# Two local-attention stages: query blocks of 64 packed two to a unit, the maxima subtracted by VectorE, one exponential for a unit

## The chip, the cores and the metric

The program runs on the 8 NeuronCores of one Trainium2 chip. Every core computes one batch element (512 rows of 128 features) through all eight stages with its own copy of all weights; no data passes between cores. The metric is the device time in microseconds of the slowest core. Each core has five engines with a queue of instructions each: TensorE (PE, with weight loads shown as PEld), VectorE (DVE), ScalarE (ACT), GpSimd (POOL), and SyncE (SP), which here only issues the weight transfers.

## The reference

The model is a chain of eight blocks, each wrapped as `x = x + layernorm(block(layernorm(x)))`. The change touches blocks two and four, `L0_ffn` (6 layers, 16 heads, window 32) and `L1_ffn` (2 layers, 8 heads, window 64). Both are stacks of local-attention layers with a gated MLP:

```python
qkv = h @ wqkv                         # h: token-shifted x; q, k, v per head of 64
q = l2norm(q) * qs; k = l2norm(k) * ksc
q, k = rotary_xpos(q, k)
sim = einsum('bhwid,bhwjd->bhwij', bq * 8, bk)      # bk: this window and the one before
mask = (i < j) | (i > j + WINDOW) | (j == -1)
sim = where(mask, -finfo.max, sim)
attn = softmax(sim, axis=-1)
out = einsum('bhwij,bhwjd->bhwid', attn, bv)
x = x + out @ wo
h = layernorm(shift(x)) @ w1 + b1; a, g = split(h)
x = x + (a * gelu(g)) @ w2 + b2
```

A query sees itself and the WINDOW keys before it. So a block of n consecutive queries needs n + WINDOW keys.

## The kernel before, in words

The program is written by hand for each engine: every stage gives one function per engine, each engine runs its instructions in program order, and a counting semaphore per engine and stage (`Results`) carries the waits. No scheduler reorders anything. So an instruction that waits holds back all that stands behind it on its engine.

Both stages are one function, `local_layers`. A layer is worked in two chunks of 256 rows (two tiles of 128 rows), so `l0ffn` has 12 chunks and `l1ffn` has 4. Chunk i+1's front part is woven into chunk i's back part, and chunk i-1's MLP into chunk i's front part.

One chunk consists of these pieces (the names are those of the code, lines are of the kernel before):

- `turn_input` (L1113) turns the 256 rows, `keep_input` on ScalarE (L813) and `rest_of_input` on VectorE (L961) split them into an upper and a lower part.
- `project` (L1119) makes q or k of one tile, four times (u = 0 to 3) in a chunk. ScalarE squares it (`square`, L821), VectorE sums the squares (`norms`, L971) and rotates (`rotate`, L984 and L990), ScalarE takes the root (`root`, L827), VectorE the reciprocal (`over_length`, L999), GpSimd adds and scales (L780, L787), PE turns it (`turn_unit`, L1155) and ScalarE keeps it (`keep_turned`, L835).
- `project_values` (L1119 too) makes v in pieces of 512 columns, each in three passes. All pieces go through one PSUM bank, bank 7: a piece waits until VectorE has copied the one before (`keep_values`, L1015).
- The attention runs in units of 8 heads by a block of queries. `scores` adds the mask (L1170) and q by k (L1174) in one of two pairs of PSUM banks; `maximum` (L1004) takes the row maxima, negated; `exponent` (L844) makes the 8 exponentials of a unit, one for each head with its own bias; `sums` (L1008, L1010); GpSimd scales (L796); `turn_probs` (L1184); `keep_probs` (L851); `weigh_values` (L1201); `keep_out` (L857).
- Then `mix_heads` (L1210), `add_attention` (L1020), `shift_tokens` (L1219), the norm, `gate_and_up` (L1236), gelu (L875), `hidden` (L1042), `down` (L1247), `add_mlp` (L1048).

Before, a block has QT = 128 - WINDOW queries and 128 keys. In `l0ffn` that is 96 queries; 256 rows make blocks of 96, 96 and 64, and with two groups of 8 heads NU = 6 units in a chunk. v is laid out in one block of 128 keys for each query block: PIECES = 6. In `l1ffn` a block has 64 queries, NU = 4 and PIECES = 4. A unit's probabilities stand on 96 (64) partitions by 8 x 128 elements. `AHEAD` and `FEW` place the next chunk's front part among the units: from step AHEAD (5 of 6) on, PE projects the next chunk's q and k between the turns and products of the last units, and `step_of` gives each of the first steps one piece of v.

`pr` and `va` are filled with zeros once before each stage (L774, L775); the first work of PE and VectorE in the stage waits for all fills (`PADS`).

Of the kernel before, what the change touches and what calls it, by code (L numbers as in the profile page):

```python
# [2477 lines left out]
```

## Time and profile before

| | |
|---|---|
| three runs | 1350.52 us median (1342.96 to 1351.89) |
| the profiled execution | 1343.27 us; span 1341.5 us on the slowest core, core 0 (1321.5 to 1341.5) |
| granted TensorE clock, core 0, mean | 0.906 |
| busy over the span | PE 80%, PEld 60%, DVE 68%, ACT 53%, POOL 49% |
| 230 to 280 us, inside `l0ffn`, busy of 50 us | PE 44.19, DVE 39.05, ACT 38.22, POOL 38.30; clock 1.00 |
| 870 to 1040 us, `l1ffn`, busy of 170 us | PE 132.33, DVE 104.01, ACT 95.47, POOL 75.54; clock 0.84 |

`l0ffn` runs from about 135 to 770 us, `l1ffn` from about 862 to 1048 us; together they are 60% of the span. A chunk of `l0ffn` takes 49.65 us: its first maximum starts at 220.78 us in one and at 270.43 us in the next. A chunk of `l1ffn` takes 40.7 us.

A row of a timeline gives the start, the time from the first start to the last end of the merged instructions, the engine, the line, the operation with what it writes and reads, the shape and the count, and in brackets how long the engine stood idle before and what ended that. PE rows overlap: a matmul's end lies after the start of the next, so what a group costs PE is read from start to start. A matmul of fp32 operands leaves two records, a transposition one.

### The profile page before, as it was taken

To read this page: it belongs to the slowest core of one execution; us is meant where nothing else is said; L and a number is where in the kernel's file an instruction comes from. 1 tells how busy PE (TensorE), PEld (TensorE's weight loads), DVE (VectorE), ACT (ScalarE), POOL (GpSimd) and SP (SyncE) were. 2 spreads that over 40 slices of the span, in tenths; PEclk is the share of its full clock that TensorE was granted. 3 is DMA by queue.
4 is the path that set the end of the run, shared out by engine and by line. 5 is a ranking of instruction groups with operands and counts; after the bars stand their busy time and mean duration, and the time that the engine had idled before them with its cause. 6 is when DMAs were issued, how large, how long until landed. Compare 5 with 4: busy or idle time off the path is not lost. (4 is left out here: it accounts for less than half of the span.)

```text
span 1341.5 us, 21207 instructions; the slowest of 8 cores (1321.5 to 1341.5 us)
## 1 busy us (share of the span) xinstructions
PE 1069.0 (80%) x8001; PEld 804.9 (60%) x8001; DVE 908.5 (68%) x1779; ACT 710.8 (53%) x1716; POOL 650.9 (49%) x450
## 2 busy tenths in 40 slices
PE   6996388898899898899899779678887885875842
PEld 4774256666667667667666546546665664653632
DVE  3664477877877877787787264365665467679867
ACT  3442267777777687687676346355556350221221
POOL 1440656946936936946855135443642041738000
PEclk8898589999999999999999789868889897887975
DMA  6001100100110100100000040100000300000000
GB/s 208 1 2 36 49 1 1 50 33 1 50 33 1 50 33 1 50 33 1 1 2 1 0 135 1 62 1 1 1 1 1 138 0 0 18 1 0 0 1 8
DMA packets 4612, 34.00 MB, mean 25 GB/s; under 512 B 416, under 2 KB 1440, under 8 KB 2080
## 3 DMA queue, kind: packets, MB, share of 16 engines
q1 hardware_dynamic: 4512, 32.64, 7.1%
q8 instruction: 65, 1.06, 0.3%
q14 instruction: 35, 0.29, 0.1%
HBM read 32.38 MB, written 0.26 MB: 24 GB/s over the span
## 5 line engine op out<-in xcount | busy, mean ns | idle before, releaser
L796 POOL TENSOR_TENSOR l0ffn_pr<-l0ffn_pr,l0ffn_rec 96x1024 f32<-96x1024 f32 x72 | 136.5, 1896 | 181.7 <-DVE l0ffn_rec L1010 181.7
L844 ACT ACTIVATE l0ffn_pr<-ps,l0ffn_negmax 96x128 f32<-96x128 f32 x576 | 155.1, 379 | 34.5 <-DVE l0ffn_negmax L1004 33.9
L1119 PE MATMUL ps<-l0ffn_wqkv_upper,l0ffn_hT 128*128 128x512 f32 (+1 forms) x336 | 118.6, 435 | 36.7 <-DVE l0ffn_r L990 13.9
L780 POOL TENSOR_TENSOR l0ffn_rq<-l0ffn_rq,l0ffn_r 128x1024 f32<-128x1024 f32 x48 | 114.9, 2393 | 22.5 <-DVE l0ffn_r L990 22.5
L1004 DVE TENSOR_REDUCE l0ffn_negmax<-ps 96x8 f32<-96x1024 f32 x72 | 86.5, 1202 | 13.2 <-PE ps L1174 11.9
L1008 DVE TENSOR_REDUCE l0ffn_sm<-l0ffn_pr 96x8 f32<-96x1024 f32 x72 | 87.0, 1209 | 9.4 <-ACT l0ffn_pr L844 9.0
L787 POOL TENSOR_TENSOR l0ffn_rq<-l0ffn_rq,l0ffn_rn 128x1024 f32<-128x1024 f32 x48 | 91.4, 1904 | 3.8
L1119 PEld LDWEIGHTS ps<-l0ffn_wqkv_upper,l0ffn_hT 128*128 128x128 f32 (+1 forms) x336 | 54.7, 190 | 58.5 <-issue 25.3
L1174 PEld LDWEIGHTS ps<-l0ffn_kT,l0ffn_qT 64*96 64x96 f32 (+1 forms) x1152 | 60.7, 152 | 31.3 <-issue 31.3
L1184 PE MATMUL ps<-ident,l0ffn_pr 128*128 128x128 f32 x576 | 78.6, 280 | 0.0
L1174 PE MATMUL ps<-l0ffn_kT,l0ffn_qT 64*96 64x128 f32 (+1 forms) x1152 | 75.7, 271 | 0.0
L851 ACT ACTIVATE l0ffn_pT<-ps 128x768 f32<-128x768 f32 x72 | 59.0, 819 | 26.6 <-PE ps L1184 26.1
L1201 PE MATMUL ps<-l0ffn_pT,l0ffn_va 128*64 128x96 f32 x1152 | 64.8, 255 | 8.0 <-ACT l0ffn_aoT L857 7.3
L1201 PEld LDWEIGHTS ps<-l0ffn_pT,l0ffn_va 128*64 128x64 f32 x1152 | 51.4, 139 | 32.2 <-ACT l0ffn_aoT L857 15.1
L1184 PEld LDWEIGHTS ps<-ident,l0ffn_pr 128*128 128x128 f32 x576 | 64.6, 142 | 9.2 <-issue 0.2
L1119 PE MATMUL ps<-l0ffn_wqkv_lower,l0ffn_hT 128*128 128x512 f32 (+1 forms) x168 | 67.7, 403 | 0.0
L283 PE MATMUL ps<-ones,ident 128*128 128x128 f32 x288 | 46.4, 337 | 23.9 <-DVE bn_st L230 23.9
L1015 DVE COPY l0ffn_va<-ps 128x512 f32<-128x512 f32 (+1 forms) x72 | 48.5, 674 | 24.1 <-PE ps L1119 24.1
L821 ACT ACTIVATE l0ffn_squares<-ps 128x512 f32<-128x512 f32 x96 | 52.8, 613 | 20.6 <-PE ps L1119 20.6
L990 DVE TENSOR_TENSOR l0ffn_r<-ps,l0ffn_tables_scaled 128x512 f32<-128x512 f32 x96 | 61.3, 679 | 0.0
L971 DVE TENSOR_REDUCE l0ffn_n_or_least<-l0ffn_squares 128x16 f32<-128x1024 f32 x48 | 56.6, 1180 | 6.5 <-ACT l0ffn_squares L821 6.5
L283 PEld LDWEIGHTS ps<-ones,ident 128*128 128x128 f32 x288 | 45.1, 251 | 25.0 <-issue 25.0
(465 smaller groups left out, 2752.3 us busy)
## 6 DMA issues: line engine op xcount, KB each, us to landing
weights<-in_l0ffn_qkv SPq DMA_DIRECT2D x6, 1600.0 KB, 7.2
weights<-in_l0ffn_rest SPq DMA_DIRECT2D x6, 1049.0 KB, 4.9
weights<-in_l2ffn SPq DMA_DIRECT2D x1, 2288.0 KB, 10.6
weights<-in_l3attn SPq DMA_DIRECT2D x1, 2209.0 KB, 15.5
weights<-in_l2attn SPq DMA_DIRECT2D x1, 1990.0 KB, 10.8
weights<-in_l0attn SPq DMA_DIRECT2D x1, 1712.0 KB, 10.2
weights<-in_l1ffn_qkv SPq DMA_DIRECT2D x2, 832.0 KB, 12.4
weights<-in_l1ffn_rest SPq DMA_DIRECT2D x2, 793.0 KB, 14.7
```

What stands on the lines that cost most here:

```text
L283: nc.tensor.matmul(C.ps[:, 0, 0:P], C.ident[:, :], C.ones[:, :], start=True, stop=True)
L780: nc.gpsimd.tensor_tensor(rq[:, u], rq[:, u], r2[:, u % 2], ALU.add).then_inc(*G(i, "rot", u))
L787: nc.gpsimd.tensor_tensor(v, v, rn[:, u % 2, :].unsqueeze(2).to_broadcast([P, H, E]), ALU.mult).then_inc(*G(i, "unit", u))
L796: nc.gpsimd.tensor_tensor(pr[0:QT, n % 4], pr[0:QT, n % 4], rec[0:QT, n % 4, :].unsqueeze(2).to_broadcast([QT, 8, P]), ALU.mult).then_inc( ...
L844: nc.scalar.activation(pr[0:QT, n % 4, h, :], ps[0:QT, 2 * (n % 2) + h // 4, o:o + P], ACT.Exp, bias=nm[0:QT, n % 4, h:h + 1]).then_inc(*A ...
L990: last = nc.vector.tensor_tensor(dst[:, :, a:a + E // 2], banks[:, :, b:b + E // 2], sn[:, a:a + E // 2].unsqueeze(1).to_broadcast([P, H, ...
L1004: nc.vector.tensor_reduce(nm[0:QT, n % 4, :], s, AX, ALU.max, negate=True).then_inc(*V(i, "negmax", n))
L1008: nc.vector.tensor_reduce(sm[0:QT, n % 4, :], pr[0:QT, n % 4], AX, ALU.add).then_inc(*V(i, "sum", n))
L1119: product = nc.tensor.matmul(out, hT[:, part, at:at + n], w[:, col:col + 512], start=(k == 0), stop=(k == 2))
L1174: product = nc.tensor.matmul(ps[0:nq[j], 2 * (n % 2) + h % 2, o:o + nk[j]], qT[r:r + E, c, QT * j:QT * j + nq[j]], kT[r:r + E, c, at:at + ...
L1184: product = nc.tensor.transpose(ps[:, 4 + h // 4, h % 4 * P:(h % 4 + 1) * P], pr[:, n % 4, h, :], C.ident[:, :])
L1201: product = nc.tensor.matmul(ps[r:r + 64, 6, c:c + QT], va[:, j, v:v + E], pT[:, n % 2, h % 2 * 4 + h // 2, :], start=True, stop=True)
```

## The change

The block of queries becomes BQ = 64 in both stages, and a unit holds two of them: the queries of one 128-row tile, block 0 on partitions 0 to 63 and block 1 on 64 to 127, each against its own 64 + WINDOW keys (NK = 96 in `l0ffn`, 128 in `l1ffn`). NU falls from 6 to 4 and from 4 to 2. A unit then has 16 products of q by k (64 queries by NK keys) in place of 8, and 16 products with v in place of 8. v has one block of NK keys for each 64 queries: PIECES becomes 2 NU, 8 in `l0ffn` (6 before) and 4 in `l1ffn`.

`maximum` no longer negates; a second VectorE instruction subtracts the maxima and writes the scores from PSUM to `pr`. `exponent` is one in-place instruction over the whole unit, with no bias. `scores` of unit n waits for the subtraction of unit n-2, before for its last exponential. The fills of `va` and `pr` are dropped. `AHEAD` and `FEW` are gone; the order of the chunk's second half is written out anew on PE, ScalarE and GpSimd.

```diff
-    QT = P - WIN
+    NK = BQ + WIN
...
-    W = -(-TC // QT)
+    NB = TC // BQ
     U = 2 * CT
-    NU = W * HG
+    NU = CT * HG
     CHUNKS = NC * DEPTH
 
-    AHEAD = max(NU - 1, 4)
-
-    PIECES = W * INNER // 512
-    step_of = [min(m + 1, AHEAD - 1) for m in range(PIECES)]
-
-    FEW = NU // 2 - 1
+    PIECES = 2 * NU
+    step_of = [min(m // 2, NU - 2) + 1 for m in range(PIECES)]
...
-        nc.gpsimd.memset(va[:, :, :], 0.0).then_inc(pads, 1)
-        nc.gpsimd.memset(pr[:, :, :, :], 0.0).then_inc(pads, 1)
...
         def exponent(i, n):
 
-            eng.wait_ge(*V.at(i, "negmax", n))
-            if n >= 4:
-                eng.wait_ge(*PE.at(i, "pT", n - 4))
-            for h in range(8):
-                o = h % 4 * P
-                nc.scalar.activation(pr[0:QT, n % 4, h, :], ps[0:QT, 2 * (n % 2) + h // 4, o:o + P], ACT.Exp,
-                                     bias=nm[0:QT, n % 4, h:h + 1]).then_inc(*A(i, "exp", n, h))
+            eng.wait_ge(*V.at(i, "centred", n))
+            nc.scalar.activation(pr[:, n % 4], pr[:, n % 4], ACT.Exp).then_inc(*A(i, "exp", n))
...
+            turns = following and (i + 1) % NC == 0
+            for n in range(1, NU):
+                if n == 3:
+                    keep_probs(i, 0)
+                exponent(i, n)
+                if turns and n in (1, 2):
+                    upper_part((i + 1) // NC, n - 1)
...
+            if NU > 2:
+                keep_probs(i, 1)
+            if following:
+                keep_input(i + 1)
+            if turns:
+                upper_part((i + 1) // NC, 2)
+            if following:
+                square(i + 1, 0)
+            if NU > 2:
+                keep_out(i, 0)
+            keep_probs(i, NU - 2)
+            if NU > 2:
+                keep_out(i, 1)
+            if following:
+                square(i + 1, 1)
+            keep_probs(i, NU - 1)
+            if following:
+                root(i + 1, 0)
+            keep_out(i, NU - 2)
+            if following:
+                root(i + 1, 1)
+                square(i + 1, 2)
+            keep_out(i, NU - 1)
+            if following:
+                square(i + 1, 3)
...
         def maximum(i, n):
-            s = ps[0:QT, 2 * (n % 2):2 * (n % 2) + 2, :].rearrange("p b (h n) -> p (b h) n", n=P)
             eng.wait_ge(*PE.at(i, "S", n))
-            nc.vector.tensor_reduce(nm[0:QT, n % 4, :], s, AX, ALU.max, negate=True).then_inc(*V(i, "negmax", n))
+            nc.vector.tensor_reduce(mx[:, n % 4, :].rearrange("p (b h) -> p b h", b=2), score(n), AX,
+                                    ALU.max).then_inc(*V(i, "max", n))
+            eng.wait_ge(*V.last())
+            if n >= 4:
+                eng.wait_ge(*PE.at(i, "pT", n - 4))
+            most = mx[:, n % 4, :].rearrange("p (b h) -> p b h", b=2).unsqueeze(3).to_broadcast([P, 2, 4, NK])
+            nc.vector.tensor_tensor(pr[:, n % 4].rearrange("p (b h) k -> p b h k", b=2), score(n), most,
+                                    ALU.subtract).then_inc(*V(i, "centred", n))
...
-            for h in range(8):
-                r, c, o = h % 2 * E, 4 * g + h // 2, h // 2 * P
-                product = nc.tensor.matmul(ps[0:nq[j], 2 * (n % 2) + h % 2, o:o + nk[j]],
-                                           qT[r:r + E, c, QT * j:QT * j + nq[j]],
-                                           kT[r:r + E, c, at:at + nk[j]],
-                                           start=False, stop=True, skip_group_check=True)
+            for h in range(0, 8, 2):
+                for b in (0, BQ):
+                    for k in range(2):
+                        r, c = k * E, 4 * g + h // 2
+                        product = nc.tensor.matmul(score(n)[b:b + BQ, k, h // 2, :],
+                                                   qT[r:r + E, c, t * P + b:t * P + b + BQ],
+                                                   kT[r:r + E, c, at + b:at + b + NK],
+                                                   start=False, stop=True, skip_group_check=True)
...
+            if attn and HG == 2:
+                scores(i, 1)
             if attn:
+                turn_unit(i, 3)
+            if attn and HG == 1:
                 scores(i, 1)
...
+            for n in range(1, NU):
+                if n >= 2:
                     scores(i, n)
...
+                project_values(i, pieces[0])
+                if n == 3:
+                    turn_probs(i, 0)
+                project_values(i, pieces[1])
                 for m in pieces[2:]:
                     project_values(i, m)
```

The pieces of v on VectorE, in the second half of the chunk. Names: `l0ffn_va` is a piece of v copied out of bank 7, `l0ffn_sm` and `l0ffn_rec` the sums and reciprocals of a unit. Before:

```order
L1004 TENSOR_REDUCE l0ffn_negmax<-ps 96x8 [waits l0ffn_pe_done]
L1015 COPY l0ffn_va<-ps 128x512 [waits l0ffn_pe_done]
L1008 TENSOR_REDUCE l0ffn_sm<-l0ffn_pr 96x8 [waits l0ffn_act_done]
L1010 RECIPROCAL l0ffn_rec<-l0ffn_sm 96x8 [waits l0ffn_dve_done]
L1015 COPY l0ffn_va<-ps 96x512 [waits l0ffn_pe_done] x2
L961 TENSOR_TENSOR l0ffn_hT<-ps,l0ffn_hT 64x256 [waits l0ffn_act_done]
```

After, from the third unit's maximum on:

```order
L1011 TENSOR_REDUCE l0ffn_max<-ps 128x8 [waits l0ffn_pe_done]
L1017 TENSOR_TENSOR l0ffn_pr<-ps,l0ffn_max 128x768 [waits l0ffn_dve_done]
L1029 COPY l0ffn_va<-ps 96x512 [waits l0ffn_pe_done]
L1022 TENSOR_REDUCE l0ffn_sm<-l0ffn_pr 128x8 [waits l0ffn_act_done]
L1024 RECIPROCAL l0ffn_rec<-l0ffn_sm 128x8 [waits l0ffn_dve_done]
L1029 COPY l0ffn_va<-ps 96x512 [waits l0ffn_pe_done] x3
L969 TENSOR_TENSOR l0ffn_hT<-ps,l0ffn_hT 64x256 [waits l0ffn_act_done]
L969 TENSOR_TENSOR l0ffn_hT<-ps,l0ffn_hT 64x256
L1022 TENSOR_REDUCE l0ffn_sm<-l0ffn_pr 128x8 [waits l0ffn_act_done]
```

Before, every unit's step has one copy and the last two stand together; after, the steps have two, two and four, three of the last four in a row, and the next chunk's input (`l0ffn_hT`) comes behind them.

ScalarE at the joint of two chunks that are in different layers (`l0ffn_norm` is the root of a length, which needs another function table than the exponential; `l0ffn_pT` is `keep_probs`). Before:

```order
L851 ACTIVATE l0ffn_pT<-ps 128x768 [waits l0ffn_pe_done]
L813 ACTIVATE l0ffn_hT<-ps 64x256 [waits l0ffn_pe_done] x2
L844 ACTIVATE l0ffn_pr<-ps,l0ffn_negmax 96x128 [waits l0ffn_pe_done,l0ffn_dve_done]
...
L857 ACTIVATE l0ffn_aoT<-ps 128x4x96 [waits l0ffn_pe_done]
L851 ACTIVATE l0ffn_pT<-ps 128x768 [waits l0ffn_pe_done]
L827 ACT_TABLE_LOAD
L827 ACTIVATE l0ffn_norm<-l0ffn_n 128x16 [waits l0ffn_dve_done]
```

After:

```order
L849 ACTIVATE l0ffn_pT<-ps 96x1024 [waits l0ffn_pe_done]
L816 ACTIVATE l0ffn_hT<-ps 64x256 [waits l0ffn_pe_done] x2
...
L855 ACTIVATE l0ffn_aoT<-ps 128x4x128 [waits l0ffn_pe_done]
L824 ACTIVATE l0ffn_squares<-ps 128x512 [waits l0ffn_pe_done]
L824 ACTIVATE l0ffn_squares<-ps 128x512
L849 ACTIVATE l0ffn_pT<-ps 96x1024 [waits l0ffn_pe_done]
L830 ACT_TABLE_LOAD
L830 ACTIVATE l0ffn_norm<-l0ffn_n 128x16 [waits l0ffn_dve_done]
```

Before, the table load stands behind `keep_probs` of the fifth of six units, and one more `keep_probs` comes after it; after, it stands behind `keep_probs` of the last unit.

## Rows read from the trace of the kernel before

**Rows 1.** Groups by form: busy us, mean ns of one, idle before.
```profile
L844 ACT ACTIVATE l0ffn_pr<-ps,l0ffn_negmax 96x128 f32<-96x128 f32 x576 | 155.1, 379 | 34.5 <-DVE l0ffn_negmax L1004 33.9
L1008 DVE TENSOR_REDUCE l0ffn_sm<-l0ffn_pr 96x8 f32<-96x1024 f32 x72 | 87.0, 1209 | 9.4 <-ACT l0ffn_pr L844 9.0
L1004 DVE TENSOR_REDUCE l0ffn_negmax<-ps 96x8 f32<-96x1024 f32 x72 | 86.5, 1202 | 13.2 <-PE ps L1174 11.9
L835 ACT ACTIVATE l0ffn_kT<-ps 128x1024 f32<-128x1024 f32 x24 | 24.8, 1034 | 16.3 <-PE ps L1155 16.3
```

**Rows 2.** Timeline, all engines, second half of a chunk of `l0ffn`.
```profile
236.05 0.59 PE L1170 MATMUL ps<-l0ffn_mask,ident_bf 128*128 128x512 bf16 x2
236.58 0.88 PE L1174 MATMUL ps<-l0ffn_kT,l0ffn_qT 64*64 64x96 f32 x16
...
239.33 0.68 DVE L1015 COPY l0ffn_va<-ps 128x512 f32<-128x512 f32 x1
...
240.15 0.67 PE L1119 MATMUL ps<-l0ffn_wqkv_upper,l0ffn_hT 128*96 128x512 f32 x2 [0.92 <-DVE l0ffn_va L1015]
...
240.98 0.88 PE L1201 MATMUL ps<-l0ffn_pT,l0ffn_va 128*64 128x96 f32 x16
...
241.79 1.09 PE L1184 MATMUL ps<-ident,l0ffn_pr 128*128 128x128 f32 x8
...
242.92 0.81 ACT L851 ACTIVATE l0ffn_pT<-ps 128x768 f32<-128x768 f32 x1 [0.43 <-PE ps L1184]
...
243.84 0.78 ACT L813 ACTIVATE l0ffn_hT<-ps 64x256 fp32r<-64x256 f32 x2
...
244.65 0.88 DVE L961 TENSOR_TENSOR l0ffn_hT<-ps,l0ffn_hT 64x256 fp32r<-64x256 f32 x2 [0.35 <-ACT l0ffn_hT L813]
...
245.63 0.70 PE L1119 MATMUL ps<-l0ffn_wqkv_upper,l0ffn_hT 128*128 128x512 f32 x2 [0.59 <-POOL l0ffn_pr L796]
```

**Rows 3.** Timeline of PE, from `scores` of unit 1 to the next `shift_tokens`.
```profile
225.22 0.59 PE L1170 MATMUL ps<-l0ffn_mask,ident_bf 128*128 128x512 bf16 x2
...
227.72 1.50 PE L1247 MATMUL ps<-weights,l0ffn_hid 128*128 128x128 f32 x12
228.98 0.71 PE L1119 MATMUL ps<-l0ffn_wqkv_upper,l0ffn_hT 128*128 128x512 f32 x2
...
267.54 0.49 PE L1219 MATMUL ps<-l0ffn_yb,ident 128*128 128x128 f32 x2 [1.01 <-DVE l0ffn_yb L1020]
```

**Rows 4.** Timeline of ACT, the table load ahead of the roots.
```profile
254.18 1.28 ACT L827 ACT_TABLE_LOAD   x1
255.47 0.22 ACT L827 ACTIVATE l0ffn_norm<-l0ffn_n 128x16 f32<-128x16 f32 x1
```

**Rows 5.** Timeline of DVE, norm and rotation of one u.
```profile
258.54 1.16 DVE L971 TENSOR_REDUCE l0ffn_n_or_least<-l0ffn_squares 128x16 f32<-128x1024 f32 x1
...
259.83 1.21 DVE L984 TENSOR_TENSOR l0ffn_rq<-ps,l0ffn_tables_scaled 128x1024 f32<-128x1024 f32 x1
260.97 1.28 DVE L990 TENSOR_TENSOR l0ffn_r<-ps,l0ffn_tables_scaled 128x512 f32<-128x512 f32 x2
```

**Rows 6.** Timeline of PE in `l1attn` and `l1ffn`: products in column tiles.
```profile
801.21 1.07 PE L1467 MATMUL ps<-l1attn_pT,l1attn_va 128*32 128x128 f32 x16
...
911.09 0.69 PE L1201 MATMUL ps<-l1ffn_pT,l1ffn_va 128*64 128x64 f32 x16
```

**Rows 7.** Timeline of PE and windows: one gap, the clock after it, `l0ffn`'s clock.
```profile
907.08 1.02 PE L1119 MATMUL ps<-l1ffn_wqkv_upper,l1ffn_hT 128*128 128x512 f32 x2 [2.10 <-DVE l1ffn_hT L961]
...
909.00:911.00 2.00, 2.00 (x20) 1.80 (x16) 1.75 (x4) 0.54 (x2) 1.42 (x1) 0.58 0.00 0
230.00:280.00 50.00, 44.19 (x392) 33.87 (x392) 39.05 (x63) 38.22 (x92) 38.30 (x23) 1.00 0.10 34
```

**Rows 8.** Timeline of POOL, the fills ahead of `l0ffn` and `l1ffn`.
```profile
142.31 3.52 POOL L775 MEMSET l0ffn_pr<- 128x4096 f32 x1
...
868.55 3.52 POOL L775 MEMSET l1ffn_pr<- 128x4096 f32 x1
```

More of the change, by code:

```diff
@@ L90 @@
                ("rows", 4 * D), ("mask", 2 * 2 * 2 * P), ("cw", D), ("wo", D), ("w1", 4 * P), ("w2", 4 * D)),
-    "l0ffn": (("tables", 4 * NT * 64), ("mask", 2 * 4 * P), ("shift", 2 * P)),
+    "l0ffn": (("tables", 4 * NT * 64), ("mask", 2 * 4 * (BQ + WIN0)), ("shift", 2 * P)),
     "l1attn": (("cols", 4), ("headmask", 8), ("wq", D), ("wk", D), ("wv", 8 * D), ("bv", 8 * D)),
-    "l1ffn": (("tables", 4 * NT * 64), ("mask", 2 * 4 * P), ("shift", 2 * P)),
+    "l1ffn": (("tables", 4 * NT * 64), ("mask", 2 * 4 * (BQ + WIN1)), ("shift", 2 * P)),
     "l2attn": (("w_in", 4 * P), ("conv_w", 2 * 4), ("cols", 2 * 2), ("w_dt", 2 * 2 * P), ("w_b", 2 * 64),
@@ L736, in loaded, with score, piece @@
         return C.loaded[f"{name}_{pack}"], 16
+    def score(n):
+        pair = 2 * (n % 2)
+        return ps[:, pair:pair + 2, 0:4 * NK].rearrange("p b (h n) -> p b h n", n=NK)
     def tile(i, t):
         return i % NC * CT + t
+    def piece(m):
+        n, b = divmod(m, 2)
+        return n // HG * 2 + b, n % HG
     def tiles(i):
@@ L1138, in project_values @@
         def project_values(i, m):
-            j, hf = divmod(m, halves)
+            j, hf = piece(m)
             have_split(i // NC, 2)
@@ L1195, in weigh_values @@
                 eng.wait_ge(*V.at(i - 1, "y"))
-            if n == max(0, AHEAD - 4) and i + 1 < CHUNKS:
+            if n == 0 and i + 1 < CHUNKS:
                 eng.wait_ge(*V.at(i + 1, "hT", 1))
-            for h in range(8):
-                r, c, v = h % 2 * 64, h // 2 * QT, (8 * g + h) * E
-                product = nc.tensor.matmul(ps[r:r + 64, 6, c:c + QT], va[:, j, v:v + E],
-                                           pT[:, n % 2, h % 2 * 4 + h // 2, :], start=True, stop=True)
+            for b in range(2):
+                for h in range(8):
+                    r, o, v = h % 2 * 64, h // 2 * P + b * BQ, (8 * g + h) * E
+                    product = nc.tensor.matmul(ps[r:r + 64, 6, o:o + BQ], va[0:NK, 2 * t + b, v:v + E],
+                                               pT[0:NK, n % 2, h % 2 * 4 + h // 2, b * BQ:(b + 1) * BQ],
+                                               start=True, stop=True)
             product.then_inc(*PE(i, "O", n))
@@ L1284, in pe @@
             following = i + 1 < CHUNKS
[L1285 to L1286 removed]
+            for n in range(1, NU):
+                if n >= 2:
                     scores(i, n)
[L1288 to L1291 removed]
                 pieces = [m for m in range(PIECES) if step_of[m] == n]
[L1293 to L1308 removed]
+                project_values(i, pieces[0])
+                if n == 3:
+                    turn_probs(i, 0)
+                project_values(i, pieces[1])
                 for m in pieces[2:]:
                     project_values(i, m)
[L1311 to L1313 removed]
+            if NU > 2:
+                turn_probs(i, 1)
+            if following:
+                turn_input(i + 1)
+                project(i + 1, 0)
+            if NU > 2:
+                weigh_values(i, 0)
+            turn_probs(i, NU - 2)
+            if NU > 2:
+                weigh_values(i, 1)
+            if following:
+                project(i + 1, 1)
+            weigh_values(i, NU - 2)
+            turn_probs(i, NU - 1)
+            if following:
+                project(i + 1, 2)
+            weigh_values(i, NU - 1)
+            if following:
                 project(i + 1, 3)
```

127 lines of the change are left out of this document (37 added, 90 removed).

## Prediction

> **What bounds the kernel now.** I read the page's busy shares first, then the windows by stage, then the timelines of single chunks. Over the whole span no engine is full, so the shares do not name a bound. In `l0ffn`, 635 of the 1341.5 us, PE is busy 44.19 of 50 us at clock 1.00 and VectorE 39.05 [rows 7]. That is close to full, but a chunk's 49.65 us is longer than either engine's work. It is a chain that runs through all engines in program order, with PE or VectorE working in nearly every link. The reader should look for two things in the timelines. One is what a single-buffered bank costs: PE stood 0.92 us before a piece of v until the copy of the piece before it had ended [rows 2]. The other is where a chunk closes: `shift_tokens` waits for VectorE's `add_attention`, which stands behind the last rotation [rows 3]. From `scores` of unit 1 to that point the chunk before takes 267.54 - 225.22 = 42.3 us [rows 3], and what follows, up to `scores` of unit 1 again, is hardly touched: `scores` of unit 0 grows by 0.4 us beside VectorE's norm, on which PE waits anyway. So I compare this stretch.
>
> **What each operation costs.** ScalarE loses 576 exponentials of 379 ns, 155.1 us in `l0ffn` [rows 1], and gets 48 instructions of 768 elements of about 0.81 us, the copy of that shape [rows 2]: 116 us less. GpSimd's scaling and the copies shrink with the number of units. ScalarE and GpSimd waited for others in this stretch, so none of this is on the path by itself. VectorE's maximum and sum of 1024 elements take 1202 and 1209 ns [rows 1]; for 768 elements they lie between 0.75 of that, 0.90, and the same, 1.20; I take 0.94, near the proportional end. The subtraction reads PSUM with a broadcast operand like the rotation, 1.21 us for 1024 [rows 5], again 0.94 of 0.90 to 1.20. Per chunk VectorE has 4 x (0.94 + 0.94 + 0.94) = 11.3 in place of 6 x 2.41 = 14.5 us, but two copies more of 0.68.
>
> On PE the mask is 384 columns in place of 512; a pair took 236.58 - 236.05 = 0.53 [rows 2], now 0.40. A group of 16 records of 96 columns costs 0.81 from start to start (240.98 to 241.79 [rows 2]), and the scores of 64 by 64 by 96 last as long, 0.88 to their last end [rows 2]. A unit has 32 such records now: 1.6, with the mask 2.0. Products with v have 64 columns: 0.69 for 16 to the last end [rows 6], some 0.61 to the next start, so 1.22 for 32. A piece of v is 0.83 (240.15 to 240.98 [rows 2]), a projection twice that less overlap, 1.6. Eight transpositions are 0.87, and `keep_probs` started 1.13 after them [rows 2]. Per chunk PE does 4 x 2.0 of scores (9.0 before), two groups of transpositions less (-1.7), two pieces of v more (+1.7), and as much with v (4.9): 1.0 us less of some 43.
>
> How many tiles of the array run at once is the open price. Sixteen records of 128 columns in four column tiles took 1.07 us [rows 6], no faster per column than two tiles, so I take two. The bounds are 0.8 and 1.6 us for 32 records. The Trainium skill, "TensorEngine Tiling (Array Packing)", section Tiling Modes, counts four independent 64 by 64 tiles; by it the scores would cost 0.8, and the sum would be 26 us lower.
>
> **The chain after, link by link**, from `scores` of unit 1, in us, with hand-overs of 0.10 to 0.16 as they stand between the rows (240.01 to 240.15, 244.62 to 244.65, 245.53 to 245.63 [rows 2]):
>
> First part, to the turn of unit 1. Scores 2.0, `turn_unit` 0.87, `down` 1.26 (227.72 to 228.98 [rows 3]), piece 0 0.83: 4.96. Piece 1 stands ahead of `scores` of unit 2 and waits for the copy: 0.98 + 0.83, then 2.0: 8.8. Piece 2 is free. Piece 3 waits for copy 2, which stands on VectorE behind maximum and subtraction of unit 2: 0.12 + 1.88 + 0.65 + 0.14 + 0.83: 12.4; PE is idle 1.9 of it. Scores of unit 3 2.0, then piece 4 and the turn of unit 0 beside maximum and subtraction 2.0, copy 4 and hand-over 0.79, piece 5 0.83: 18.0. Pieces 6 and 7 each wait for a copy: 2 x 1.81; turn of unit 1 0.87: 22.5. The steps are fewer, but each piece of v now costs a round trip.
>
> Second part, to the next chunk's projection. On ScalarE `keep_probs` of unit 1 stands ahead of `keep_input`: 0.26 + 1.03 [rows 1] + 0.78, then VectorE 0.88 and hand-overs 0.13 [rows 2]: 3.1, at 25.6. PE has only `turn_input` to do, and is idle 2.85 where it was idle 0.59 [rows 2].
>
> Third part, PE alone: project 1.6, weigh 1.22, turn 0.87, weigh 1.22, project 1.6, weigh 1.22, turn 0.87: 8.6, at 34.2.
>
> Fourth part: the roots. `keep_probs` of the last unit, then the table load 1.28 [rows 4], root and reciprocal 0.4: 0.26 + 1.03 + 1.28 + 0.4 = 3.0, at 37.2. VectorE's second rotation waits for it, and the last projection for that rotation, so PE idles again, about 2.7 us. Before, the load lay behind the fifth of six units. The load ended at 255.46 and the root started at 255.47 [rows 4]. The Trainium skill, "ScalarE: Activation LUTs", What ACT_TABLE_LOAD costs, adds a drain of about 1380 ns to each switch; by it the sum would be 11 x 1.38 = 15 us higher. This trace does not agree, 0.01 us stands there.
>
> Fifth part, VectorE: one u takes 260.97 + 1.28 - 258.54 = 3.7 [rows 5], less its norm 2.4. Rotation 1, then u 2 and 3, two reciprocals, `add_attention`: 2.4 + 7.4 + 0.2 + 0.5 = 10.5, at 47.9.
>
> So the stretch grows by 47.9 - 42.3 = 5.6 us.
>
> **The clock.** After PE's gap of 2.10 us, ended at 907.08, the next two products took 1.02 us where 0.70 is usual, and the window from 909 to 911 has 0.58 [rows 7]. If the fall came with those products and the low level is 0.50, full clock returned at about 910.7, so 3.4 us stood at the lower level, 1.2 in place of 2.4 GHz, and PE lost 1.7 us of work. `l0ffn`, with gaps near 1 us, stood at 1.00 [rows 7]. After the change two gaps of each chunk are longer than 2.1 us, and behind both PE is the link that counts: the third part, and projection, `turn_unit` and the root behind them. I take 1.7 for each; bounds 0 and 3.4. Together 5.6 + 3.4 = 9.0 us for each joint of two chunks.
>
> **The sum.** 11 joints x 9.0 = +99. The fills: 3.52 for `pr` [rows 8] and, by its 3072 of 4096 elements, 2.6 for `va`; all waited for them: -6.1. Last chunk: no joint, 0. In `l1ffn` the fills give -3.5 - 1.8 = -5.3 [rows 8]; per chunk two units of 3.6 us of VectorE stand where four of 2.4 stood, but all four pieces of v run in one row, and `scores` of unit 1 now waits for `keep_turned`, behind gelu, table load and an exponential. I reckon this as no change of the chain, one gap of about 3 us more in each of four chunks (4 x 1.7), 1.7 for the one joint where the projection waits for GpSimd's second split, and 2.6 in the last chunk: +11.1, net +5.8, between -7 and +13. Total 1343.3 + 99 - 6.1 + 5.8 = **1442 us**. It is made against the profiled execution, 1343.27 us; the runs' median, 1350.52, is 0.5% higher, inside my range.
>
> **The rivals.** *Load decides, not the chain* (faster). If PE reached each piece of v later than its copy ended, the round trips would vanish and the period would fall by PE's 1.0 us of saved work: -11, in `l1ffn` two groups of transpositions less in each of four chunks, -7, fills -11.4: 1314 us. It decides when other PE work of at least 0.98 us stands between two pieces. For it: PE is the fullest engine, and the wait at a piece was 0.92 us where it showed [rows 2]. Against it: the order now puts pieces 5, 6 and 7 in a row. Chance 0.08.
>
> *The clock holds*: as computed without the 3.4 us and the 4 x 1.7: 1442 - 37 - 7 = 1398. For it: a gap's effect hangs on what PE did around it, and I have one row. Chance 0.20.
>
> *Four tiles at once*: 0.8 less for three units' scores on the chain, 11 x 2.4 = 26: 1416; with the clock holding too 1372. The page on tiling named above speaks for it, the 1.07 us of four column tiles against. Chance 0.13.
>
> *A third drop*: the 1.9 us idle before piece 3 also lowers the clock, +1.7 x 11: 1461. Chance 0.13.
>
> *Half covered*: joints cost 1 us or so, the fills pay for it, no measurable change, 1343 to 1355. Chance 0.06. The forecast itself 0.40.
>
> That the exponential stays eight instructions is excluded by the instruction lists; the unit really is one.
>
> **The range.** 1385 to 1475 leaves out the faster and the unchanged case, the double one at 1372, and a lower clock that lasts twice as long. A measurement tells 1% from no change here. Faster by over 1%: 0.08; within: 0.06; slower: 0.86.
>
> **What would show it.** Right: in `l0ffn` a period of 57 to 60 us; PE idle before `project` 0 on `l0ffn_hT` for nearly 3 us and before `project` 3 on the rotation; copies of `l0ffn_va` each waiting for PE, PE for them; `over_length` waiting for ScalarE; clock 0.85 to 0.93 in place of 1.00; VectorE and ScalarE less busy. Wrong: a period below 50 us; PE over 90% busy; 32 score records in 0.8 us; the table load ahead of the last `keep_probs`. My sum fails if the gaps are shorter because PE is late elsewhere, or if the subtraction costs 1.2 us.

## The result, and the profile after

The change makes the kernel slower. Its first four runs: 1431.25 us median (1413.98 to 1442.87), ratio 1.052, 95% interval 1.033 to 1.071. Two of them, the profiled one among them, were disturbed by a lower clock on one die; so the kernel was run again beside the experiments: **1414.28 us** median of 4 (1413.38 to 1416.8) against 1342.86 for the kernel before, ratio **1.053 (1.049 to 1.057)**. Rows and comparisons of "the change" below are of that second profile, on core 0 unless said (span 1407.8 us; before 1341.5).

The page of the change, its slowest core:

```profile
span 1415.0 us, 21344 instructions; the slowest of 8 cores (1390.3 to 1415.0 us)
PE 1047.3 (74%) x8521; PEld 782.7 (55%) x8521; DVE 881.8 (62%) x1763; ACT 564.0 (40%) x1004; POOL 561.2 (40%) x414
PEclk9997789889899998998897988977789898788975
```

The clock row of the kernel before, in the same 40 slices:

```profile
PEclk8898589999999999999999789868889897887975
```

Every engine has less to do or as much, and each is idle for longer: ScalarE fell by 147 us, GpSimd by 90, VectorE by 27, and the span grew. The clock row has lost its unbroken nines of `l0ffn`. The groups by form (busy, mean ns | idle before) answer to [rows 1]:

```profile
L1185 PE MATMUL ps<-l0ffn_kT,l0ffn_qT 64*64 64x96 f32 x1536 | 49.9, 276 | 0.0
L1017 DVE TENSOR_TENSOR l0ffn_pr<-ps,l0ffn_max 128x768 f32<-128x768 f32 x48 | 45.9, 957 | 1.7
L1011 DVE TENSOR_REDUCE l0ffn_max<-ps 128x8 f32<-128x768 f32 x48 | 45.9, 955 | 24.3 <-PE ps L1185 24.3
L1022 DVE TENSOR_REDUCE l0ffn_sm<-l0ffn_pr 128x8 f32<-128x768 f32 x48 | 45.2, 942 | 0.3
L843 ACT ACTIVATE l0ffn_pr<-l0ffn_pr 128x768 f32<-128x768 f32 x48 | 40.2, 838 | 53.7 <-DVE l0ffn_pr L1017 53.5
```

PE's timeline in the second half of one chunk, to the next `shift_tokens`, shows where a chunk waits:

```profile
456.43 0.89 PE L1185 MATMUL ps<-l0ffn_kT,l0ffn_qT 64*64 64x96 f32 x32
457.25 0.70 PE L1129 MATMUL ps<-l0ffn_wqkv_upper,l0ffn_hT 128*96 128x512 f32 x2
...
460.08 0.68 PE L1129 MATMUL ps<-l0ffn_wqkv_upper,l0ffn_hT 128*96 128x512 f32 x2 [1.89 <-DVE l0ffn_va L1029]
...
461.26 1.26 PE L1185 MATMUL ps<-l0ffn_kT,l0ffn_qT 64*64 64x96 f32 x32
462.45 1.17 PE L1129 MATMUL ps<-l0ffn_wqkv_upper,l0ffn_hT 128*96 128x512 f32 x2
...
467.04 0.68 PE L1129 MATMUL ps<-l0ffn_wqkv_upper,l0ffn_hT 128*96 128x512 f32 x2 [0.87 <-DVE l0ffn_va L1029]
...
473.34 0.71 PE L1129 MATMUL ps<-l0ffn_wqkv_upper,l0ffn_hT 128*128 128x512 f32 x2 [2.52 <-POOL l0ffn_tables_scaled L767]
...
485.37 1.15 PE L1213 MATMUL ps<-l0ffn_pT,l0ffn_va 96*64 96x64 f32 x32 [1.83 <-ACT l0ffn_norm L830]
487.44 0.70 PE L1129 MATMUL ps<-l0ffn_wqkv_upper,l0ffn_hT 128*128 128x512 f32 x2 [0.92 <-DVE l0ffn_r L998]
...
495.50 0.49 PE L1232 MATMUL ps<-l0ffn_yb,ident 128*128 128x128 f32 x2 [1.11 <-DVE l0ffn_yb L1033]
```

A unit's 32 records take 0.82 us from start to start (456.43 to 457.25). Before the fourth piece of v PE stands 1.89, before the first projection 2.52, before the last products with v 1.83, before the last projection 0.92. At 461.26 the same 32 records take 1.19 to the next start (462.45): the clock has fallen behind the first of these gaps, from 1.00 between 459 and 461 us to 0.50 between 463 and 465.

For the gap of 2.52 the row names GpSimd's tables, and those of the next chunk name nothing ("issue"). What ends last before 473.34 is VectorE's half of the input, at 473.24:

```profile
472.36 0.88 DVE L969 TENSOR_TENSOR l0ffn_hT<-ps,l0ffn_hT 64x256 fp32r<-64x256 f32 x2 [1.91 <-ACT l0ffn_hT L816]
```

One period of `l0ffn`, from a `shift_tokens` to the next, was 49.0 or 49.6 us before. Now it is between 52.8 and 58.2 us on one core, though the chunks hold the same instructions and nearly the same waits; the granted clock tells them apart (length, PE, PEld, DVE, ACT, POOL busy, clock):

```profile
442.74:495.50 52.76, 40.45 (x443) 31.01 (x443) 37.37 (x63) 28.33 (x43) 32.05 (x21) 0.97 0.10 32
669.25:727.38 58.13, 45.50 (x442) 34.46 (x442) 37.38 (x63) 28.00 (x43) 32.87 (x22) 0.85 0.00 1
```

**Where the 66.3 us of core 0 lie.** To the first `shift_tokens` of `l0ffn` -2.6; ten periods of 56.88 in place of 49.32, +75.6; the last period -3.7; from there to the first `shift_tokens` of `l1ffn` -6.2; its three periods +3.7; all behind it -0.6. On cores 0, 1, 3, 5 and 7 the ten periods have a mean of 55.8 us (55.1 to 56.9) at a mean clock of 0.90; over all eight cores it is 55.9 (54.8 to 56.9). The fills are gone: PE's idle time before the first turn of the stages was 12.80 and 10.44 us, now 6.53 and 6.79. The first two rows are of the kernel before:

```profile
146.23 0.66 PE L1113 MATMUL ps<-ident,y 128*128 128x128 f32 x2 [12.80 <-POOL l0ffn_hid L776]
872.47 0.66 PE L1113 MATMUL ps<-ident,y 128*128 128x128 f32 x2 [10.44 <-POOL l1ffn_hid L776]
```
```profile
138.34 0.66 PE L1123 MATMUL ps<-ident,y 128*128 128x128 f32 x2 [6.53 <-POOL l0ffn_hid L779]
934.61 0.66 PE L1123 MATMUL ps<-ident,y 128*128 128x128 f32 x2 [6.79 <-POOL l1ffn_hid L779]
```

### The profile page after: what moved, and what is told of

The parts are those of the page before. It is cut to its first block and busy times, and to the rows that moved or that the text cites. A ratio compares the mean times of both kernels' runs of the same rounds, so it can differ in the third digit from the quotient of the medians.

```text
span 1439.6 us, 21327 instructions; the slowest of 8 cores (1394.0 to 1439.6 us)
## 1 busy us (share of the span) xinstructions
PE 1082.2 (75%) x8504; PEld 814.9 (57%) x8521; DVE 883.2 (61%) x1763; ACT 565.2 (39%) x1004; POOL 559.0 (39%) x414
## 5 line engine op out<-in xcount | busy, mean ns | idle before, releaser
L1129 PE MATMUL ps<-l0ffn_wqkv_upper,l0ffn_hT 128*96 128x512 f32 (+1 forms) x384 | 157.8, 499 | 102.7 <-DVE l0ffn_va L1029 60.8
L799 POOL TENSOR_TENSOR l0ffn_pr<-l0ffn_pr,l0ffn_rec 128x768 f32<-128x768 f32 x48 | 70.6, 1470 | 277.1 <-DVE l0ffn_rec L1024 277.1
L1129 PEld LDWEIGHTS ps<-l0ffn_wqkv_upper,l0ffn_hT 128*96 128x96 f32 (+1 forms) x384 | 70.2, 216 | 145.2 <-issue 100.3
L783 POOL TENSOR_TENSOR l0ffn_rq<-l0ffn_rq,l0ffn_r 128x1024 f32<-128x1024 f32 x48 | 114.5, 2385 | 53.3 <-DVE l0ffn_r L998 53.3
L1029 DVE COPY l0ffn_va<-ps 96x512 f32<-96x512 f32 x96 | 65.7, 684 | 42.0 <-PE ps L1129 39.3
L979 DVE TENSOR_REDUCE l0ffn_n_or_least<-l0ffn_squares 128x16 f32<-128x1024 f32 x48 | 57.1, 1190 | 52.4 <-ACT l0ffn_squares L824 52.4
L1213 PE MATMUL ps<-l0ffn_pT,l0ffn_va 96*64 96x64 f32 x1536 | 68.3, 256 | 21.4 <-ACT l0ffn_norm L830 18.9
L1213 PEld LDWEIGHTS ps<-l0ffn_pT,l0ffn_va 96*64 96x64 f32 x1536 | 61.3, 167 | 39.7 <-ACT l0ffn_norm L830 23.6
L1164 PE MATMUL ps<-ident,l0ffn_rq 128*128 128x128 f32 x384 | 62.4, 317 | 3.2 <-POOL l0ffn_rq L790 2.0
L1195 PE MATMUL ps<-ident,l0ffn_pr 128*96 128x128 f32 x384 | 64.7, 325 | 0.0
L284 PE MATMUL ps<-ones,ident 128*128 128x128 f32 x288 | 45.6, 334 | 23.9 <-DVE bn_st L231 23.9
L1164 PEld LDWEIGHTS ps<-ident,l0ffn_rq 128*128 128x128 f32 x384 | 54.3, 165 | 8.7 <-POOL l0ffn_rq L790 3.6
L992 DVE TENSOR_TENSOR l0ffn_rq<-ps,l0ffn_tables_scaled 128x1024 f32<-128x1024 f32 x48 | 57.7, 1203 | 0.4
```

The source lines that it names most:

```text
L284: nc.tensor.matmul(C.ps[:, 0, 0:P], C.ident[:, :], C.ones[:, :], start=True, stop=True)
L783: nc.gpsimd.tensor_tensor(rq[:, u], rq[:, u], r2[:, u % 2], ALU.add).then_inc(*G(i, "rot", u))
L799: nc.gpsimd.tensor_tensor(pr[:, n % 4], pr[:, n % 4], rec[:, n % 4, :].unsqueeze(2).to_broadcast([P, 8, NK]), ALU.mult).then_inc(*G(i, "pr ...
L979: nc.vector.tensor_reduce(n2_or_least[:, x, :, 0], sq[:, x, :].rearrange("p (h e) -> p h e", h=H), AX, ALU.add).then_inc(*V(i, "n2sum", u))
L992: nc.vector.tensor_tensor(dst, banks, cs.unsqueeze(1).to_broadcast([P, H, E]), ALU.mult).then_inc(*V(i, "cos", u))
L1029: nc.vector.tensor_copy(va[0:NK, j, hf * 512:(hf + 1) * 512], C.bank(7, NK)).then_inc(*V(i, "va", m))
```

## Experiments

All ratios are to the kernel before, timed on the same chip. "Period" is the mean of ten periods of `l0ffn` on core 0, "clock" the granted one over these ten. Gains are differences of ratios to the change (1.053), times 1342 us.

| kernel | median us | ratio (95%) | period | clock |
|---|---|---|---|---|
| the change, again | 1414.28 | 1.053 (1.049 to 1.057) | 56.9 (five cores 55.8) | 0.88 (0.90) |
| roots early | 1375.23 | 1.026 (1.024 to 1.028) | 53.3 | 0.93 |
| input early | 1368.31 | 1.021 (1.015 to 1.026) | 52.4 | 0.92 |
| two banks for v | 1361.79 | 1.016 (1.012 to 1.021) | 52.9 | 0.89 |
| all three | 1272.6 | 0.950 (0.947 to 0.953) | 45.1 | 1.00 |
| scores by block | 1433.06 | 1.069 (1.063 to 1.074) | 57.4 | 0.89 |
| before + subtraction | 1418.67 | 1.055 (1.050 to 1.060) | 54.6 | 0.97 |
| waits filled | 1385.26 | 1.032 (1.028 to 1.037) | 53.3 | 0.96 |
| change, 8 exponentials | 1378.68 | 1.026 (1.022 to 1.031) | 53.2 | 0.92 |
| all three, 8 exponentials | 1264.42 | 0.944 (0.937 to 0.950) | 44.0 | 1.00 |
| all three, `l1ffn` too | 1264.84 | 0.941 (0.937 to 0.946) | 45.1 | 1.00 |
| the last two together | 1248.56 | **0.926 (0.918 to 0.935)** | 44.0 | 1.00 |

**The change again.**

> The changed kernel as it is, once more, beside the experiments of this call: a ratio of 1.045 to 1.06 to the kernel before, l0ffn's period 53 to 57 us, and the same waits of TensorE: 1.89 before the fourth piece of v, 2.31 to 2.52 before the first projection, 1.83 before the last products with v. If the later stages took longer in the profile of the change for a reason of the change, they do so here too (theory: they do not; 304 us from the last shift_tokens of l1ffn to the end in the kernel before, 311 in that profile).

As expected; the stretch behind `l1ffn` took 303.7 us on core 0 (304.3 before).

**Roots early.** On ScalarE:

```diff
-            keep_probs(i, NU - 1)
             if following:
                 root(i + 1, 0)
             keep_out(i, NU - 2)
+            keep_probs(i, NU - 1)
```

> The changed kernel with one thing moved on ScalarE, in both stages: the table load with the first root and the copy of the third unit's output (of the first unit's in l1ffn) stand ahead of the last copy of turned probabilities instead of behind it. Chain theory: the 1.83 us that TensorE stands before the last products with v (2.51 us in l1ffn) goes, and the fall of the clock behind it in most chunks: 1.8 to 3.5 us for each of 11 joints, 20 to 38 us, and 5 to 8 us in l1ffn. Against the kernel before 1.01 to 1.035 in place of 1.052. Rival, VectorE's tail decides: the rotations and sums of squares behind it take as long as before and the last projection only waits longer for them, so the ratio stays at 1.05 and the gap moves to the last projection.

37 us of gain (1.053 - 1.026), inside the range that chain theory gave. In the change the last products with v waited for `keep_out` of the third unit, which stood behind a table load and a root (ScalarE of the change, a later chunk than above):

```profile
538.63 1.02 ACT L849 ACTIVATE l0ffn_pT<-ps 96x1024 f32<-96x1024 f32 x1 [1.01 <-PE ps L1195]
539.67 1.28 ACT L830 ACT_TABLE_LOAD   x1
540.97 0.22 ACT L830 ACTIVATE l0ffn_norm<-l0ffn_n 128x16 f32<-128x16 f32 x1
541.09 0.58 ACT L855 ACTIVATE l0ffn_aoT<-ps 128x512 f32<-128x512 f32 x1
```

With roots early PE's wait there is 0.61 in place of 1.83, the 0.92 before the last projection is gone too, and no other wait grew:

```profile
575.35 1.15 PE L1213 MATMUL ps<-l0ffn_pT,l0ffn_va 96*64 96x64 f32 x32 [0.61 <-ACT l0ffn_pT L849]
```

**Input early.** On PE (`keep_input` and `rest_of_input` move with it):

```diff
                 project_values(i, pieces[0])
+                if n == 3 and following:
+                    turn_input(i + 1)
                 if n == 3:
                     turn_probs(i, 0)
```

> The changed kernel with the next chunk's input taken earlier, in l0ffn alone: TensorE turns it behind the fifth piece of v, ScalarE and VectorE split it before the copy of the second unit's turned probabilities, and GpSimd splits the first third of the next layer's weights one unit earlier. Chain theory: the 2.31 to 2.52 us that TensorE stands before the first projection shrinks to below 0.5, with the fall of the clock behind it: 2 to 3.7 us per joint, 22 to 40 us in all, ratio to the kernel before 1.02 to 1.035. Rival, load of VectorE: its split of the input (0.88 us) now stands among the copies of v, which TensorE waits for; the wait only moves there and the ratio stays at 1.045 to 1.055.

43 us of gain, slightly above the range; PE has no wait of 0.4 us or more left before the first projection. A part of it moved, as the rival had it: in some chunks the last piece of v waits 1.2 to 1.7 us in place of 0.87.

**Two banks for v.**

```diff
-            if m >= 1:
-                eng.wait_ge(*V.at(i, "va", m - 1))
+            if m >= 2:
+                eng.wait_ge(*V.at(i, "va", m - 2))
...
-            in_passes(C.bank(7, NK), i,
+            in_passes(C.bank(7 - m % 2, NK), i,
```

> The changed kernel with a second bank for v in both stages: odd pieces go to bank 6, even ones to bank 7, so that a piece waits for the copy of the piece before the last. Nothing else is moved; the next chunk's input and the first products with v, which use bank 6 too, wait for the last copy. Chain theory: TensorE's waits before pieces 1, 3, 5, 6 and 7 (0.87, 1.89, 1.02, 0.87, 0.87 us, 5.5 in all) go, until VectorE's own work, 13.6 us from the last add_mlp on, is the bound: 3.5 to 5 us per chunk of l0ffn, 40 to 60 us in all, ratio to the kernel before 1.00 to 1.02. Rival, VectorE is the bound already: at most 1 us per chunk, ratio above 1.04.

Two more waits that bank 6 needs belong to it: the next chunk's input and every group of products with v wait for the last copy of v. 49 us of gain. Counted from 0, pieces 1 and 3 wait no more and piece 5 only 0.3 us; pieces 6 and 7 keep 1.55 and 0.74, behind VectorE's work:

```profile
448.53 0.68 PE L1131 MATMUL ps<-l0ffn_wqkv_upper,l0ffn_hT 128*96 128x512 f32 x2 [1.55 <-DVE l0ffn_va L1029]
450.18 0.68 PE L1131 MATMUL ps<-l0ffn_wqkv_upper,l0ffn_hT 128*96 128x512 f32 x2 [0.74 <-DVE l0ffn_va L1029]
```

The clock is 0.89 where the change has 0.88, so this gain is nearly all waits.

**All three together.**

> All three edits in one: roots early, input early (here behind the seventh piece of v), two banks for v (the eighth piece in bank 7 again). Theory, the loss is the order of the joint and not the packed units: the three gains nearly add, with the clock above 0.9 again: 1.052 less 0.07 to 0.10, so 0.95 to 0.985 of the kernel before. Rival, the packed units cost by themselves (more VectorE work on the path: maximum and subtraction in a row ahead of every exponential): no order gets below 1.00.

This kernel also moves the sixth piece of v ahead of the turn of unit 0 on PE, which none of the three alone does. 0.103 of gain, where the three alone sum to 0.096. The rival falls: in an order that suits them the packed units are 5% faster than the kernel before in its order. The clock of `l0ffn` is back at 1.00.

Another rival was not tested: no run gives the kernel before the same edits. In its `l0ffn` the waits at these places are 0.92 before a piece of v, 0.59 before the first projection [rows 2], and 0.65 or 0.83 behind the roots, here the latter:

```profile
501.20 0.71 PE L1119 MATMUL ps<-l0ffn_wqkv_upper,l0ffn_hT 128*128 128x512 f32 x2 [0.83 <-DVE l0ffn_r L990]
```

They sum to 2.3 us. By this estimate the edits could have given the kernel before 2.3 of the 4.2 us that lie between its period of 49.3 and 45.1, and the rest would be the packing's.

**Scores by block.**

```diff
-            for h in range(0, 8, 2):
-                for b in (0, BQ):
+            for b in (0, BQ):
+                for h in range(0, 8, 2):
```

> The changed kernel with one loop of the scores turned round: all heads of block 0 first, then all of block 1, so that products that follow each other lie in the two row halves of one column half and never in four quadrants. Quadrant theory: the 32 records of a unit take 0.82 us now because four tiles run at once; in this order they take 1.6, the price that the prediction took, and three units of the joint lie on the chain: 2.4 us per joint, 26 us, ratio to the kernel before about 1.07. Rival, the order of records does not matter or the products are hidden behind VectorE: 0.82 us as now, or ratio unchanged at 1.05.

The ratio is as expected, the time of the records is not: 1.21 us, between the two values (PE, to the next start). Three units at 0.39 us more are 1.2 us a joint, 13 us in all; the median rose by 19, so a part of the agreement is not explained.

```profile
636.54 1.27 PE L1185 MATMUL ps<-l0ffn_kT,l0ffn_qT 64*64 64x96 f32 x32
637.75 0.47 PE L1129 MATMUL ps<-l0ffn_wqkv_upper,l0ffn_hT 128*96 128x512 f32 x1
```

That the order alone takes them from 0.82 to 1.21 shows that neighbours in different quadrants overlap. Why 32 such records take 1.21 when 16 took about 0.8 in the kernel before [rows 2] was not settled. An estimate that fits all three figures is a fixed part of 0.4 us for each group, and 0.4 more for every 16 records in one column half or every 32 in four quadrants; no run varies the count alone.

**The subtraction alone, on the kernel before.**

> The kernel before with one part of the change alone: units, order and fills as before; VectorE subtracts the maxima (96 partitions by 1024 elements) and one exponential takes a whole unit. ScalarE gets about 12 us shorter per chunk of l0ffn, VectorE 6 x 1.2 = 7.2 us longer, 46 of 50 us. Theory: VectorE works in nearly every link of the chain, so a part of its 7.2 us shows, 0 to 5 us per chunk: ratio 1.00 to 1.05, most likely 1.02. Rival, the exponentials were on the chain: maximum, subtraction and exponential of a unit take 3.4 us where maximum and eight exponentials took 4.2, and the ratio is 0.98 to 0.99.

5.5%, more than the likeliest value and just beyond the end of the range. VectorE's timeline of one unit's step, which stands three times in a row:

```profile
620.89 1.21 DVE L1008 TENSOR_REDUCE l0ffn_sm<-l0ffn_pr 96x8 f32<-96x1024 f32 x1
622.13 0.20 DVE L1010 RECIPROCAL l0ffn_rec<-l0ffn_sm 96x8 f32<-96x8 f32 x1
622.25 1.17 DVE L999 TENSOR_REDUCE l0ffn_negmax<-ps 96x8 f32<-96x1024 f32 x1
623.46 1.22 DVE L1004 TENSOR_TENSOR l0ffn_pr<-ps,l0ffn_negmax 96x1024 f32<-96x1024 f32 x1
624.60 0.68 DVE L1015 COPY l0ffn_va<-ps 128x512 f32<-128x512 f32 x1
625.19 1.21 DVE L1008 TENSOR_REDUCE l0ffn_sm<-l0ffn_pr 96x8 f32<-96x1024 f32 x1
```

From 616.0 to 630.9 us VectorE never stops, one unit each 4.3 us. A mean load of 45.6 of 54.6 us hides a stretch with a load of all. PE pays for it at bank 7, since each copy of v stands behind a subtraction; where the kernel before has one wait of 0.92 for a copy, this one has three:

```profile
621.12 0.71 PE L1119 MATMUL ps<-l0ffn_wqkv_upper,l0ffn_hT 128*128 128x512 f32 x2 [1.28 <-DVE l0ffn_va L1015]
625.42 0.71 PE L1119 MATMUL ps<-l0ffn_wqkv_upper,l0ffn_hT 128*128 128x512 f32 x2 [1.24 <-DVE l0ffn_va L1015]
629.72 1.14 PE L1119 MATMUL ps<-l0ffn_wqkv_upper,l0ffn_hT 128*96 128x512 f32 x2 [2.49 <-DVE l0ffn_va L1015]
```

The clock fell from 1.00 to 0.97 as well; how much of the 5.5% is the clock's was not separated.

**The waits filled**, three times in a chunk of `l0ffn`:

```diff
+                eng.wait_ge(*V.at(i, "centred", NU - 2))
+                keep_busy(0, 8)
                 project(i + 1, 0)
```

> The changed kernel with work for TensorE that nobody reads in three of its waits of each chunk of l0ffn: eight products of the mask (384 columns, about 0.21 us each) ahead of the fourth piece of v, of the first projection and of the last products with v, in banks that are free there. The waits themselves stay. Clock theory: the granted clock of l0ffn rises from 0.90 to near 1.00, and the time falls by what the low level cost: 2 to 4 us per chunk, 25 to 45 us, ratio to the kernel before 1.02 to 1.035. Rival, the clock's fall is hidden in the waits (what TensorE loses it would have waited for anyway): the clock rises but the ratio stays at 1.045 to 1.06.

The other two places are the fourth piece of v and the last products with v; at each the added products wait until their bank is free. 28 us of gain by work that nobody uses. The clock is 1.00 in four of ten periods and 0.94 in the other six, where it still falls behind pieces 5 to 7:

```profile
533.67:587.59 53.92, 45.84 (x466) 33.62 (x467) 37.31 (x63) 28.03 (x42) 32.87 (x22) 0.94 0.09 32
587.59:639.66 52.07, 43.03 (x466) 32.09 (x466) 37.28 (x63) 25.07 (x39) 22.89 (x13) 1.00 0.06 22
```

The second one stands for the change's chunk at full clock (the added products lie inside its waits), and its PE rows price the waits alone (first row: `scores` of unit 1; then the turn of the input, the first and the third projection, `shift_tokens`):

```profile
594.92 0.49 PE L1187 MATMUL ps<-l0ffn_mask,ident_bf 128*128 128x384 bf16 x2
...
614.91 0.38 PE L1123 MATMUL ps<-ident,y 128*128 128x128 f32 x2
...
617.82 0.70 PE L1129 MATMUL ps<-l0ffn_wqkv_upper,l0ffn_hT 128*128 128x512 f32 x2 [1.22 <-issue]
...
626.08 0.71 PE L1129 MATMUL ps<-l0ffn_wqkv_upper,l0ffn_hT 128*128 128x512 f32 x2
...
639.66 0.49 PE L1240 MATMUL ps<-l0ffn_yb,ident 128*128 128x128 f32 x2 [1.11 <-DVE l0ffn_yb L1033]
```

**The change with eight exponentials.**

> The changed kernel in its own order, without the subtraction: negated maxima and eight exponentials with a bias for each unit. It separates the packed units and their order from the subtraction. Theory: the waits at the joint do not depend on the subtraction but for the fourth piece of v, behind whose copy it stands (0.96 of 1.89 us); the exponentials are ScalarE's, which is free there: 0 to 1 us less per chunk, ratio 1.04 to 1.055. Rival, the subtraction is the main cost, as it is in the kernel before (5.5%): ratio 1.02 or less.

36 us of gain: between the two theories, nearer to the rival. PE's wait before the fourth piece of v is 0.89 in place of 1.89, as theory had it:

```profile
445.82 0.68 PE L1127 MATMUL ps<-l0ffn_wqkv_upper,l0ffn_hT 128*96 128x512 f32 x2 [0.89 <-DVE l0ffn_va L1027]
```

That is 1.0 of the 3.7 us that the period fell by. With it the clock rose from 0.88 to 0.92; that the rest is the clock's was not shown.

**All three edits with eight exponentials.**

> The kernel with all three edits of the order (ratio 0.950), but without the subtraction: negated maxima and eight exponentials of 96 columns with a bias for each unit, as before the change, now on 128 partitions. Theory, VectorE stands in front of TensorE's waits that are left (0.74, 0.67 and 0.73 us for copies of v, each behind a subtraction): 0.96 us less per unit gives 1 to 2.5 us per chunk, ratio 0.925 to 0.94. Rival, the subtraction pays: eight exponentials of about 0.35 us take 2.8 where subtraction and one exponential take 1.8, ScalarE holds the scores' banks and the turned probabilities longer, ratio 0.95 to 0.98.

0.006 of gain, less than either side had expected (0.925 to 0.94, or 0.95 and more); the intervals overlap, but the periods are clear: 44.0 for 45.1 us, 12 us in ten, and the periods of `l1ffn` lost 5 of it (113.1 for 108.0 from first to last). So what the subtraction costs hangs on the order: 5.5% in the kernel before, 2.7% in the change's order, 0.6% with two banks for v and the rest. I had costed eight exponentials at 2.8 us; their busy time is 94.2 / 48 = 2.0 a unit, though each lasts 370 ns: neighbours overlap (groups by form, the last kernel):

```profile
L852 ACT ACTIVATE l0ffn_pr<-ps,l0ffn_max 128x96 f32<-128x96 f32 x384 | 94.2, 370 | 7.4 <-DVE l0ffn_max L1024 7.3
```

**`l1ffn`'s order too.**

> The kernel with all three edits, and l1ffn's order mended too: ScalarE keeps the last turned unit ahead of the first exponential and its table load, TensorE does down and the first piece of v ahead of the scores of unit 1, VectorE adds the MLP and copies that piece ahead of their maximum. Theory: the 3.05 us that TensorE stands before the scores of unit 1 shrinks to about 1, in three chunks and the last: 4 to 8 us, ratio 0.943 to 0.948. Rival, the end of the chunk is set by VectorE's row of maxima, subtractions and sums behind it, which starts later: within 2 us of the kernel without this edit.

Faster by 9 us on core 0 up to the end of `l1ffn`, slightly more than expected, and not for the reason given: the wait did not shrink, it moved from the scores to the second piece of v (PE, all three edits; then with `l1ffn` mended), with more work done before it.

```profile
867.59 1.01 PE L1191 MATMUL ps<-l1ffn_mask,ident_bf 128*128 128x512 bf16 x2 [3.05 <-ACT l1ffn_kT L844]
```
```profile
870.95 0.71 PE L1147 MATMUL ps<-l1ffn_wqkv_upper,l1ffn_hT 128*128 128x512 f32 x2 [3.04 <-DVE l1ffn_va L1038]
```

**Both together.**

> The kernel with the mended order in both stages (ratio 0.941), and without the subtraction (0.944 against 0.950 with only the first stage's order mended). If the two gains add, 0.933 to 0.938; if the eight exponentials of 128 columns stand on l1ffn's chain now that its scores come later, 0.94 or more.

0.926, a little below the 0.933 that adding the gains allowed, though the interval (0.918 to 0.935) holds that too: the packed units, without the subtraction, in an order of their own, are 7.4% faster than the kernel before.

## Why the prediction was right, and where it missed

The sign and the mechanism were right, and most of the places; the time was 28 us too high (1442 against 1414), and one term makes up 26 of them. The period, 54.8 to 56.9 us by core, came out below the 57 to 60 that the prediction had asked for, and one of its own signs of being wrong, 32 score records in 0.8 us, came true.

- **The missed step: "How many tiles of the array run at once is the open price ... I take two."** 32 records took 0.82 us, not 1.6. The four column tiles of `l1attn` [rows 6] were the wrong neighbour: each of those products uses all 128 rows (128*32), these use 64 by 64. Doubling the 0.8 us of 16 records was the other half of the slip: by the estimate under "Scores by block" 0.4 of it is paid once. The rival "four tiles at once" gave 1416. By the Trainium skill, "TensorEngine Tiling (Array Packing)", section Tiling Modes, four independent 64 by 64 tiles run together; this trace agrees, 0.82 us.
- **The stretch.** At full clock (the rows of the filled kernel) it is 44.7 us, and 47.9 less the 2.4 of that term is 45.5. The prediction's links add to 47.7 and not to 47.9 (37.2 + 10.5), a slip of 0.2 us a joint, 2 us in the total. By parts, predicted and measured: to the turn of the input 22.5 (20.1 with the term), 19.99; to the first projection 3.1, 2.91; to the third 8.6, 8.26; from there, over the roots and VectorE's end, 3.0 + 10.5 = 13.5, 13.58.
- **The roots.** I placed all 2.7 us before the last projection. There are 0.92 there; 1.83 lie before the last products with v. I had missed that these wait for `keep_out`, behind the load. The size held, and moving it back gave 37 us.
- **The table load.** The next function started 0.02 us behind its end (540.97 after 539.67 + 1.28), as in [rows 4].
- **The clock.** Predicted 3.4 us a joint. The mean of 55.8 us against 52.07 at clock 1.00 gives 3.7. (The 3.4 us at the lower level, from which the 1.7 came, would be 3.6 by the rows that the prediction shows; the window from 907.0 to 907.5 us of the kernel before has 0.78, which puts the fall at 907.3 and makes it 3.4.) The places were partly wrong: it falls behind the fourth piece, behind pieces 5 to 7 or behind the last products, in some chunks and not in others, and sometimes not behind the 2.5 us gap. At 0.90, the mean of the five cores, some 11 of 55.8 us are at 1.2 GHz and not at 2.4, which takes 5.5 us of work from PE; 3.7 of it shows. So the rival "the clock holds" fell, and "a third drop" came true in place, not in price.
- **The prices** of maximum, subtraction and sum (0.94) were 0.955, 0.957 and 0.942 us; the exponential (0.81) 0.838.
- **The fills** gave 6.3 us in `l0ffn` (predicted 6.1) and 3.7 in `l1ffn` on core 0 (5.3).
- **`l1ffn`**, predicted +5.8 net: -2.5 on core 0, and between +3 and +15 on the other seven, since the three periods of the kernel before already differ by 6.6 us with the clock. Not better known than the bounds said.
- **"Load decides"** fell: PE's load went down and its waits went up. With the order mended the kernel is faster, as that rival had it (1272.6 against its 1314).

## What to carry to other kernels

Larger units mean fewer steps to spread the round trips over. When a change cuts the number of steps (here from 6 to 4 and from 4 to 2), lay out the hand-overs again (here bank, input and root), or the saved work turns into waits; none of the three was the change's idea, and together they turned +5.3% into -5.0%. And try each half of a two-part change alone: here the kernels without the subtraction were faster in every order in which it was tried, most where VectorE's copies of v, on which PE waits, stand behind it; the packing is in every kernel below 1.00, but how much of that the old units would have gained from the new order was not run.
